# Two normed convolution layers on one core: the last triple, the opening and the second chunk's rows in another order, and ScalarE condensing the first 19 chunks' statistics

**Profiler page.** How to read it: one execution, slowest core, us unless ns; L and a number is a source line. 1 busy time by engine, 2 the same in 40 slices (tenths; PEclk the granted TensorE clock), 3 DMA queues, 4 the chain that set the end, 5 groups by cost and what they waited for, 6 DMA issues and landing times.

```text
span 459.1 us, 6243 instructions
## 1 busy us (share of the span) xinstructions
PE 421.4 (92%) x2190; PEld 356.9 (78%) x2190; DVE 400.5 (87%) x661; ACT 226.3 (49%) x320; POOL 126.9 (28%) x160
## 2 busy tenths in 40 slices
PE   0389999998999999996889999999999999999996
PEld 0244444775787777775688989999999999999996
DVE  5889997982579999998886999999998998999785
ACT  1455777965788888886145125403312521422210
POOL 1126200003469988989601152000000000000000
PEclk9999999999999999998999999999999999999999
DMA  8970300125248888978101010000060000060016
GB/s 332 413 294 0 79 1 0 36 72 151 54 77 170 173 145 162 173 147 187 29 1 34 1 34 1 1 1 2 0 274 2 0 1 1 0 263 13 1 51 223
DMA packets 16543, 41.35 MB, mean 90 GB/s; under 512 B 2435, under 2 KB 11014, under 8 KB 15878
## 3 DMA queue, kind: packets, MB, share of 16 engines
q0 software_dynamic: 8400, 15.34, 17.6%
q1 hardware_dynamic: 8118, 25.68, 14.7%
HBM read 31.58 MB, written 9.44 MB: 89 GB/s over the span
## 4 chain that ended last, share of the span: by engine, by line
PE 57%; DVE 15%; ACT 12%; issue 5%; DMA 5%; POOL 3%; SPq 1%; DVEq 1%; ACTq 0%; POOLq 0%
PE psum L1041 34%; PE psum L881 9%; PE psum L1052 5%; DVE scratch L1244 3%; DMA xn<-x 3%; ACT scratch L685 2%; PE psum L858 2%; ACT value L626 2%; ACT psum L676 2%; DVE value L1406 2%; PE psum L846 2%; PE psum L866 2%; ACT scratch L679 2%; PE psum L962 2%; DMA value<-x 1%
## 5 line engine op out<-in xcount | busy, mean ns | idle before, releaser
L1041 PE MATMUL psum<-v_ring,u_w 128*128 128x384 f32 x1044 | 190.3, 342 | 2.7 <-DVE v_ring L1401 1.6
L1041 PEld LDWEIGHTS psum<-v_ring,u_w 128*128 128x128 f32 x1044 | 187.5, 188 | 4.1 <-DVE v_ring L1401 2.7
L781 ACT ACTIVATE v_ring<-v_buf 128x768 fp32r<-128x768 f32 x41 | 34.7, 847 | 102.4 <-PE psum L1041 48.6
L962 PE MATMUL psum<-wq_sb,scratch 128*128 128x256 f32 x288 | 72.8, 383 | 0.4 <-ACT scratch L685 0.4
L962 PEld LDWEIGHTS psum<-wq_sb,scratch 128*128 128x128 f32 x288 | 49.4, 190 | 12.9 <-DVE class_max L1253 1.4
L881 PE MATMUL psum<-xn,scratch 128*128 128x512 f32 x104 | 47.1, 613 | 1.5 <-DVE scratch L1103 1.5
L1401 DVE TENSOR_TENSOR v_ring<-v_buf,v_ring 128x768 fp32r<-128x768 f32 x41 | 40.1, 979 | 2.8 <-ACT v_ring L781 2.8
L881 PEld LDWEIGHTS psum<-xn,scratch 128*128 128x128 f32 x104 | 20.2, 197 | 26.5 <-issue 24.5
L1162 DVE TENSOR_REDUCE ext<-scratch 128x1 f32<-128x1536 f32 x24 | 40.1, 1746 | 0.0
L1244 DVE TENSOR_TENSOR scratch<-scratch,psum 128x768 f32<-128x768 f32 x24 | 22.8, 950 | 17.4 <-ACT scratch L679 12.8
L482 POOL DMA_DIRECT2D table_ring<-inverse x24 | 20.3, 847 | 63.8 <-PE psum L951 63.5
(11 more groups left out here) (156 smaller groups left out, 658.0 us busy)
## 6 DMA issues: line engine op xcount, KB each, us to landing
xn<-x SPq DMA_DIRECT2D x12, 768.0 KB, 12.0
value<-x POOLq DMA_DIRECT2D x21, 384.0 KB, 5.5
table_ring<-inverse POOLq DMA_DIRECT2D x24, 288.0 KB, 5.4
out<-value SPq DMA_DIRECT2D x2, 3072.0 KB, 9.2
region_w<-wconv SPq DMA_DIRECT2D x6, 384.0 KB, 3.3
region_w<-forward SPq DMA_DIRECT2D x1, 1728.0 KB, 19.7
out<-value SPq DMA_DIRECT2D x1, 1536.0 KB, 5.2
scratch<-x SPq DMA_DIRECT2D x3, 384.0 KB, 4.8
```

The lines of the kernel that those rows point to most:

```text
L781: act.activation(split_part(r, 0), transformed(r), ACT.Copy).then_inc(s_hi, 1)
L962: pe.matmul(query_ps[:, d], fq[:, j, a, d * P:(d + 1) * P], wq_sb[:, a, :], start=a == 0, stop=False)
L1041: last = pe.matmul(bank(r, m), u_w[:, n, p, wl, m * P:(m + 1) * P], v_ring[:, r % VS, vl, :, n // 3, n % 3:n % 3 + W], start=n == 0 and j ...
```

**Starting point.**

| | us |
|---|---|
| median of three runs | 461.09 |
| the profiled execution's own time | 461.06 |
| its span in the trace | 459.1 |
| PE busy / DVE busy / ACT busy / POOL busy | 421.4 / 400.5 / 226.3 / 126.9 |
| PE busy in 214 to 229, a stretch of 15.0 | 11.35 |
| granted clock in 216 to 220 / in 220 to 224 | 0.62 / 1.00 |
| PE and DVE busy in 250 to 258, a stretch of 8.0 | 6.88 and 7.36 |
| PE and DVE busy in 265 to 275, a stretch of 10.0 | 8.93 and 10.00 |
| PE and DVE busy in 300 to 350, a stretch of 50.0 | 50.00 and 49.21 |

**Computes.**

```python
# layer 0: x is (1, 256, 96, 96) float32
g    = gn(x)                                   # 32 groups over channels, eps 1e-5
q    = floor(255 * (abs(g) - mn) / (mx - mn))  # per channel
F    = fft2(q); FQ = abs(ifft2(high_pass(F)))
Q    = max over rows of (Wq @ FQ + bq)         # the column maxima that make the mask
V    = Wv @ g + bv
x    = x + V + V * mask
# layer 1
x    = x + conv3x3(gn(x), weight, padding=1)   # 256 channels in, 256 out
```

**Patch.**

- VectorE's aggregate of the first 21 chunks is gone. ScalarE condenses the first 19 chunks' tuples instead, in 14 small instructions, six of them with accumulated sums; VectorE's last aggregate takes 11 tuples in place of 7.
- In the last triple VectorE takes the column maxima ahead of the mask of the chunk before. GpSimd issues the last accumulating DMA behind two weight parts and not ahead of them, and makes two more weight parts behind the adds of the last chunks and not ahead of them. The order of VectorE's last statistics changes with it.
- The first position's 36 matmuls are ordered so that the 24 with the rounded part come first, and start when its first half is there; the second position likewise begins on its rounded part.
- The rows of the first chunk are split anew: GpSimd takes 3 rows of the one half and 8 of the other, VectorE 9 and ScalarE 14. VectorE writes its rows ahead of the subtractions.
- ScalarE writes the second chunk's rows one item later, behind the copy of the second product; VectorE adds that item's rows ahead of the next transform.
- `keep_clock` gets 3 + 5 + 4 in place of 6 + 7 + 4.

```diff
+EARLY = RCH - MEMBERS - 2
+HALF_TUPLE = RC // 2
...
-ACT_ROWS = 6
+POOL_ROWS = (3, 8)
...
+        early = stats[:, :, EARLY, 3:6]
+        early_n = float(EARLY * RC)
...
+        unused_ps = psum[:, 0, 0:2 * EARLY]
...
                     if tables:
                         pool.wait_ge(s_field, 3 * i + j + 1)
                         table(i + 1, j)
-                    final = i == TRIPLES - 1 and j == MEMBERS - 1
-                    if before and final:
-                        residual(i - 1, j)
                     if units:
                         weights((MEMBERS * i + j) // WSTEPS, (MEMBERS * i + j) % WSTEPS)
-                    if before and not final:
+                    if before:
                         residual(i - 1, j)
                     if i == TRIPLES - 1 and j < 2:
                         first_rows(j, (2, 0)[j])
...
             triple(TRIPLES - 1, tables=False)
-            weight_lo(NK - 1, 4)
-            weight_lo(NK - 1, 5)
...
             pool.wait_ge(s_pre, 2)
             pool.wait_ge(s_pre_scaled, 1)
             pool.tensor_tensor(pre[:, 0], pre[:, 0], pre[:, 1], ALU.add).then_inc(s_pre, 1)
+            weight_lo(NK - 1, 4)
+            weight_lo(NK - 1, 5)
...
             pool.wait_ge(s_mT, RCH)
             pool.wait_ge(s_wlo, POS * NK)
             for col in (0, W + 1):
                 pool.memset(v_ring[:, :, :, :, :, col:col + 1].rearrange("p s l t k c -> p (s l t k) c").bitcast(F32), 0.0
                             ).then_inc(s_zero, 1)
+            pool.wait_ge(s_norm, 3)
+            for k in (1, 0):
+                first = XR - POOL_ROWS[k]
+                pool.tensor_scalar(xc[:, first:XR, k], value[:, k, (first - 1) * W:(XR - 1) * W].rearrange(
+                    "p (h w) -> p h w", w=W), rstd[:, 1, k:k + 1], nbias[:, 1, k:k + 1], ALU.mult, ALU.add
+                    ).then_inc(s_rest, 1)
...
-            act.wait_ge(s_agg, 1)
-            act.activation(early[:, :, 1], mv[:, :, 0], ACT.Copy).then_inc(s_early, 1)
-            act.activation(early[:, :, 2], mv[:, :, 1], ACT.Copy, scale=early_n).then_inc(s_early, 1)
+            act.wait_ge(s_stat2, 2 * EARLY)
+            first, tuples = stats[:, :, 0, 1], stats[:, :, 0:EARLY].rearrange("p a c (h s) -> p a (c h) s", s=3)
+            spread_t = early_t[:, 1:4]
+            act.activation(early_t[:, 0], first, ACT.Copy, scale=-1.0).then_inc(s_early_t, 1)
+            act.wait_ge(s_early_t, 1)
+            for a in range(HALVES):
+                act.activation(unused_ps, tuples[:, a, :, 1], ACT.Identity, bias=early_t[:, 0, a:a + 1],
+                               accum_out=spread_t[:, 0, a:a + 1]).then_inc(s_early_t, 1)
+                act.wait_ge(s_early_t, 3 * a + 2)
+                act.activation(unused_ps, tuples[:, a, :, 1], ACT.Square, bias=early_t[:, 0, a:a + 1],
+                               accum_out=spread_t[:, 1, a:a + 1]).then_inc(s_early_t, 1)
+                act.wait_ge(s_early_t, 3 * a + 3)
+                act.activation(unused_ps, tuples[:, a, :, 2], ACT.Identity,
+                               accum_out=spread_t[:, 2, a:a + 1]).then_inc(s_early_t, 1)
+                act.wait_ge(s_early_t, 3 * a + 4)
+            for a in range(HALVES):
+                act.activation(early[:, a, 1:2], spread_t[:, 0, a:a + 1], ACT.Identity, bias=stats[:, a, 0, 1:2],
+                               scale=1.0 / (2 * EARLY)).then_inc(s_early, 1)
+            act.activation(early_t[:, 4], spread_t[:, 0], ACT.Square, scale=float(np.sqrt(HALF_TUPLE / (2 * EARLY)))
+                           ).then_inc(s_early_t, 1)
+            act.wait_ge(s_early_t, 8)
+            for a in range(HALVES):
+                act.activation(early_t[:, 5, a:a + 1], early_t[:, 4, a:a + 1], ACT.Identity,
+                               bias=spread_t[:, 2, a:a + 1], scale=-1.0).then_inc(s_early_t, 1)
+            act.wait_ge(s_early_t, 10)
+            for a in range(HALVES):
+                act.activation(early[:, a, 2:3], spread_t[:, 1, a:a + 1], ACT.Identity, bias=early_t[:, 5, a:a + 1],
+                               scale=float(HALF_TUPLE)).then_inc(s_early, 1)
...
-            rows(0, 1, XR - 1, (0,))
-            act.activation(xc[:, XR - ACT_ROWS:XR, 1], value[:, 1, (XR - 1 - ACT_ROWS) * W:(XR - 1) * W].rearrange(
-                "p (h w) -> p h w", w=W), ACT.Identity, bias=nbias[:, 1, 1:2], scale=rstd[:, 1, 1:2]).then_inc(s_rest, 1)
+            rows(0, 1, XR - 1 - POOL_ROWS[0], (0,))
             hi(1)
...
-                if r + 3 < len(ITEMS) and ITEMS[r + 3][1:] in ((0, 5), (1, 5)):
+                if r == 2:
+                    next_rows(1)
+                elif 2 < r < len(ITEMS) - 3 and ITEMS[r + 3][1:] in ((0, 5), (1, 5)):
                     c = 2 * ITEMS[r + 3][0] + ITEMS[r + 3][1] + 1
                     if c < CCH:
                         next_rows(c)
...
-            keep_clock(6, spare_ps)
-            pe.wait_ge(s_agg, 1)
-            about_sums(1, mv[:, :, 0])
-            keep_clock(7, spare_ps)
+            keep_clock(3, spare_ps)
+            pe.wait_ge(s_early, 2)
+            about_sums(1, early[:, :, 1])
+            keep_clock(5, spare_ps)
             group_sums_about(2, 0, 2)
             keep_clock(4, spare_ps)
 
-            def first_position(k):
+            def first_position(k, vl, final=False):
                 for m in range(HALVES):
                     for n in range(3 * k, 3 * k + 3):
-                        for j, (wl, vl) in enumerate(((0, 0), (0, 1), (1, 0))):
+                        for wl in range(2 - vl):
                             last = pe.matmul(bank(0, m), u_w[:, n, 0, wl, m * P:(m + 1) * P],
                                              v_ring[:, 0, vl, :, n // 3, n % 3:n % 3 + W],
-                                             start=n == 0 and j == 0, stop=n == NK - 1 and j == 2)
-                    if k == HALVES - 1:
+                                             start=n == vl == wl == 0, stop=final and n == NK - 1)
+                    if final:
...
+            def second_position():
+                for vl in range(2):
+                    if vl:
+                        pe.wait_ge(s_lo, 2)
+                    for m in range(HALVES):
+                        for n in range(NK):
+                            for wl in range(2 - vl):
+                                last = pe.matmul(bank(1, m), u_w[:, n, 1, wl, m * P:(m + 1) * P],
+                                                 v_ring[:, 1, vl, :, n // 3, n % 3:n % 3 + W],
+                                                 start=n == vl == wl == 0, stop=vl == 1 and n == NK - 1)
+                        if vl:
+                            last.then_inc(s_m, 1)
...
+            pe.wait_ge(s_first_hi, 1)
+            first_position(0, 0)
+            pe.wait_ge(s_hi, 1)
+            first_position(1, 0)
             pe.wait_ge(s_first_lo, 1)
-            first_position(0)
+            first_position(0, 1)
             pe.wait_ge(s_lo, 1)
-            first_position(1)
-            for r in range(1, len(ITEMS)):
+            first_position(1, 1, final=True)
+            pe.wait_ge(s_hi, 2)
+            second_position()
...
+                late = isinstance(i, int) and 3 * i + j >= EARLY
                 for a in range(HALVES):
-                    dve.bn_stats(stats[:, a, bass.ds(3 * i + j, 1)].rearrange("p o s -> p (o s)"),
+                    dve.bn_stats(stats[:, a, bass.ds(3 * i + j + late, 1)].rearrange("p o s -> p (o s)"),
...
+                    if last and final:
+                        columns(i)
                     if before:
                         gain(i - 1, j)
-                    if query and final:
...
             for j in range(MEMBERS):
                 gain(TRIPLES - 1, j, last_mask_ps[j])
             x1_stats(TRIPLES - 2, 1)
+            x1_stats(TRIPLES - 1, 0, last=True)
+            x1_stats(TRIPLES - 1, 1, last=True)
             x1_stats(TRIPLES - 2, 2)
-
-            dve.wait_ge(s_stat2, 2 * (RCH - MEMBERS))
-            for a in range(HALVES):
-                ins = dve.bn_aggr(mv[:, a, :], stats[:, a, 0:RCH - MEMBERS].rearrange("p c s -> p (c s)"))
-            ins.then_inc(s_agg, 1)
-            dve.wait_ge(s_agg, 1)
-            mark(dve.memset(early[:, :, 0], early_n))
-            for j in range(MEMBERS):
-                x1_stats(TRIPLES - 1, j, last=True)
-            dve.wait_ge(s_early, 2)
+            x1_stats(TRIPLES - 1, 2, last=True)
+            dve.wait_ge(s_early, 4)
             dve.wait_ge(s_about, 2)
             dve.wait_ge(dve_step, steps[0])
             dve.wait_ge(s_stat2, 2 * RCH)
-            group_norm(1, 2, 0, 2, 2 * MEMBERS + 1, 2 * (RCH - MEMBERS) - 1)
...
-                    dve.wait_ge(s_rest, 1)
+                    dve.wait_ge(s_rest, 2)
...
                     split(r + 2)
+                if paired:
+                    add_rows(r - 1)
                 if r == 2:
                     transform(r + 3)
-                if paired:
```

(63 more changed lines are left out.)

**Forecast.** The prediction took the last chunks' statistics chain as the bound up to 229 us and TensorE behind it. Norm 1.2, opening 0.7 + 0.5 and second chunk 1.8 sum to 4.2 us, thus 456.9 us, between 455.9 and 458.9.

**After the run.** New time over old: 0.992, so faster.

The changed kernel takes 457.28 us (median of 6 runs, 456.95 to 457.79) against 461.08 us; the ratio is 0.992 with a 95% interval of 0.9909 to 0.993. The profiled execution took 457.04 us with a span of 454.9 us, 4.2 us under the span of before. The prediction was 456.9 us.

What follows compares the result with a forecast made beforehand.

Steps and rivals of the forecast that it cites:

- the norm: Statistics up to the norm's constants: adds start about 1 us earlier, VectorE's 1.3 us aggregate goes; term 1.2 us.
- the two of the opening: First two positions: TensorE starts 0.7 us sooner, and a 0.5 us wait ahead of the second position goes.
- the second chunk: Second chunk's rows: VectorE no longer waits 3.4 us for the copied product; 1.8 of 2.2 us counted.
- TensorE's two waits of 1.1 us each: Second chunk: TensorE's waits for the freed bank and for the transformed rows at 271 us, paid for by VectorE's vanished wait.
- if VectorE follows: Behind the constants: TensorE bounds, so what is won before 271 us reaches the end whole on this condition.
- the earlier start: First position: TensorE starts behind half of 1.31 us of ScalarE work and behind no subtraction; 0.7 us.
- the wait ahead of the second position: Opening: this TensorE wait of 0.5 us goes, since the second position begins on the rounded part.
- The last counts: End of the norm's statistics on VectorE: the last count should end at about 224.6 us and not at 225.8.
- the last accumulating DMA: Last triple: goes out about 1.9 us later and holds up its own counts until about 222.5 us.
- ScalarE's small instructions: Norm statistics: 14 instructions near 0.25 us each have time from 217 us on and stay off the path.
- the way to the other side: First position at a lower clock after fewer keep-clock matmuls: 6.7 us given back, about 463.6 us; unlikely, slower at 0.05.
- the idle stretches: TensorE about 220 and 224 us: idles longer but below 3 us, so the clock loss was taken as unlikely.

**Why the prediction was right, and where its steps were not.**

The prediction was 4.2 us less, 456.9 us; measured are 3.8 us, 457.28 us, and in the spans of one execution each 4.2 us. The sum came out close in part by luck. Of its four terms the norm (1.2 us) is near by two misses that largely cancel, the two of the opening (1.2 us together) were about 0.6 us too large, and the second chunk (1.8 us) was about 0.5 us too small.

**The main cause is the order of the second chunk's rows.** Made alone in the kernel before, it took the time from 460.82 to 458.40 us; with this order alone put back, the changed kernel took 459.47 us against 460.75 for the kernel before in the same series, so 2.5 of the 3.8 us were gone. In the kernel before, ScalarE wrote the second chunk's rows (two instructions of 1.65 and 1.68 us and a copy of 0.53) before it copied the second product, and VectorE waited 3.36 us for that copy. With the rows behind the copy this wait is gone. The prediction counted 1.8 us for it, from TensorE's two waits of 1.1 us each (the second of them ends at 275 us in the kernel before, not at 271 as the prediction has it). The gain has to be counted on VectorE, and it also shows what was given back: 3.36 us less 1.08. VectorE's row additions now meet GpSimd's adds of the taps, and two pairs take 1.56 and 2.10 us where 1.02 is the rule, 1.62 us more; in the old order one transform took 1.49 us in place of 0.95, 0.54 us more. 3.36 - (1.62 - 0.54) is 2.28 us, and the way from the norm's constants to the convolution's eighth item is 2.22 us longer with the old order put back in the changed kernel and 2.35 us shorter with the new order alone in the kernel before. That these meetings cost what they do is read from the traces; no kernel was run without them. In one kernel, the changed one without GpSimd's two weight subtractions, the row additions kept their 1.02 us and other instructions met the taps' adds, at 1.28 us more in place of 1.62, and this way was 0.36 us shorter (42.98 us against 43.34).

**The step that failed: what bounds the opening.** The prediction took TensorE for the bound behind the constants, "if VectorE follows", and counted 0.7 us for the earlier start and 0.5 us for the wait ahead of the second position, 1.2 us. The opening is the new order and split of the work for the first two positions. TensorE does start 0.60 us sooner behind the constants (1.13 us and not 1.73), and the wait of 0.51 us is gone. But the start of the convolution's eighth item (the first behind a column item) is set by VectorE's chain from the constants, and from there to the end it is 184.1 us in every kernel but one (183.9). With the second chunk's order old, the kernels with the old and the new opening have 46.19 and 45.56 us for that chain, and with it new 43.84 and 43.34: 0.5 to 0.6 us, half of what was counted. It goes with the 0.50 us by which VectorE's first transform starts sooner behind the constants (3.70 us and not 4.20). The new split of the rows among three engines does not give this alone: with the split kept and the orders of TensorE's first two positions and of VectorE's subtractions put back, the transform started 4.15 us behind the constants, the chain was 44.29 us and the kernel took 458.04 us, 1.1 of the 3.8 us less gained. Some of that loss is this mixture's own: VectorE's first subtraction took 0.93 us beside GpSimd's rows, where it takes 0.56 in the kernel before, and the first position ran 7.83 us at a granted clock of 0.50. No run puts the whole opening back in the changed kernel.

**The norm: 1.2 us foretold, about 1 us measured, by two misses that largely cancel.** The constants start 1.28 us earlier in the two traces; 0.16 us of it stood already at 205 us, ahead of the change, and over all kernels, counted from there, the new norm part is worth 0.6 to 1.1 us. The last counts ended at 223.5 us and not at the foretold 224.6; the last accumulating DMA, issued at 215.1 us, held nothing up. Then GpSimd's two weight subtractions, which the change moves behind the adds, held VectorE's small subtraction of the group mean: it took 1.39 us, where it takes 0.16. With the two subtractions left out (short memsets in their place, so that the low parts of two weight positions are zero) it took 0.16 us again and the kernel 456.12 us, a gain of 4.6 us over the kernel before in its series in place of 3.8. The prediction saw these subtractions only as work that leaves GpSimd's path. ScalarE's small instructions stayed off the path, as foretold: the last of its results was written at 221.6 us, 2 us ahead of the last aggregate. With the norm part and its keep-clock counts put back as a whole, the kernel took 458.11 us, 1.2 of the 3.8 us less gained (0.8 us above the changed kernel's median, 1.3 us in the spans). What the aggregate's leaving VectorE, the earlier adds and the earlier column maxima are worth one by one, no run shows.

On the held instruction, the Trainium skill, "SBUF — State Buffer", section "Who interferes with whom", says that a VectorE instruction with two SBUF inputs contends with a GpSimd instruction that reads SBUF, and not with one that only writes it. The traces agree on both halves: 1.39 us beside the subtractions and 0.16 us beside the memsets. VectorE's counts, with one SBUF input, kept their 0.54 to 0.56 us beside GpSimd's adds.

**The clock, foretold as the way to the other side, fell and cost nothing.** The granted clock was 0.89 in 224 to 228 us and 0.69 in 228 to 232, after TensorE had run only a few two-column products from 223.2 to 226.0, and the first position took 7.53 us in place of 6.71. The prediction held this unlikely since the idle stretches remained below 3 us; TensorE's waits behind 217 us were 0.8, 1.0 and 1.0 us, and the clock fell all the same. It cost the position 0.8 us and not the 6.7 that the prediction feared, as only a part of it ran slow: the granted clock was 1.00 again in 232 to 236 us. With the old keep-clock counts it took 6.73 us and the kernel 457.34 us, no less, and the way from the constants to the eighth item stayed 43.34 us: TensorE waited 0.91 us ahead of the eighth item. In the changed kernel the slow position fills the very time in which TensorE would have waited for VectorE. The prediction would have charged such a loss in full, which is the same failed step again.

**What to carry to other kernels.**

Find the point from which the time to the end no longer changes, and count each part of a change on the engine whose chain reaches that point last. Here it was VectorE, so 0.8 us of lost clock and a part of TensorE's earlier start counted for nothing. When work of GpSimd is moved, look at what two-input VectorE instructions run beside its new place: 1.7 us of idle-looking subtractions were moved next to a 0.16 us instruction on the critical chain, and held it for 1.2 us.

**What the runs showed of the hardware that was not expected.**

- A VectorE instruction of two elements per partition took 1.39 us, 1.23 us over its own 0.16, through the rest of one GpSimd subtraction and the whole of the next one (two of 0.99 us as the trace has them, 223.84 to 225.52), not only to the end of the one that ran when it was issued. It took 1.37 to 1.39 us in each of the four kernels that have these subtractions there.
- Larger ones are lengthened too: VectorE's two affine halves of 384 take 1.46 to 1.47 us together beside GpSimd's rows (0.48 and 1.07 in the changed kernel), against 0.48 and 0.47 us alone, in every kernel in which GpSimd takes rows and VectorE makes both halves at once.
- The low clock fell in different places: the changed kernel had 0.61 in 216 to 220 us, 0.97 in 220 to 224 and 0.69 in 228 to 232; with the subtractions left out it was 0.64, 0.51 and 1.00. TensorE had been busy 3.54 and 2.93 of the 4 us from 216 to 220. There the low clock lengthened the keep-clock matmuls themselves, from 2.40 to 3.94 us, ahead of products on the critical chain.
- An execution took 1.8 to 2.2 us more than its span in every run.
